# Local attention steps: GpSimd's products behind the normalising, v's projection ahead of the turns, the first maximum ahead of the outputs' low part

**Profile.** How to read it: one execution, slowest core, us unless ns; L and a number is a source line. 1 busy time by engine, 2 the same in 40 slices (tenths; PEclk the granted TensorE clock), 3 DMA queues, 4 the chain that set the end, 5 groups by cost and what they waited for, 6 DMA issues and landing times. The chain is left out here.

```text
span 2051.4 us, 44735 instructions
## 1 busy us (share of the span) xinstructions
PE 1802.6 (88%) x14144; PEld 1365.1 (67%) x14144; DVE 1481.5 (72%) x4494; ACT 1199.7 (58%) x2749; POOL 858.2 (42%) x862
## 2 busy tenths in 40 slices
PE   6669999999966999999978999599999999699976
PEld 5544444444425888888856888478888887588865
DVE  6457999999927999999964444499999997544423
ACT  3215888888865777777753333277777777333321
POOL 1001333333324555555524444355555554244432
PEclk9776999999988999999998999799999999899989
DMA  4752222333212101111013221201111110122128
GB/s 164 234 181 72 66 68 63 69 74 73 61 54 75 30 27 32 33 32 32 27 36 104 62 62 31 79 27 32 32 30 30 30 32 22 58 62 62 51 83 266
DMA packets 129388, 136.33 MB, mean 66 GB/s; under 512 B 13844, under 2 KB 112936, under 8 KB 129080
## 3 DMA queue, kind: packets, MB, share of 16 engines
q1 hardware_dynamic: 129208, 134.11, 22.4%
HBM read 87.32 MB, written 46.68 MB: 65 GB/s over the span
## 5 line engine op out<-in xcount | busy, mean ns | idle before, releaser
L815 ACT ACTIVATE prob<-ps_t 128x512 f32<-128x512 f32 x576 | 313.3, 598 | 77.2 <-PE ps_t L739 71.9
L1076 POOL TENSOR_TENSOR plain<-plain 128x512 f32<-128x512 f32 x128 | 164.3, 1284 | 381.2 <-DVE plain L1596 381.2
L1450 ACT ACTIVATE plain<-plain 128x256 f32<-128x256 f32 x512 | 254.8, 499 | 68.4 <-DVE plain L1609 66.0
L876 DVE CUSTOM_DVE_ANT_0 ps_s<-ps_s,causal 128x512 f32<-128x512 f32 (+3 forms) x512 | 235.1, 521 | 16.0 <-PE ps_s L700 9.6
L597 POOL TENSOR_SCALAR_AFFINE_SELECT prob<-prob 128x256 f32<-128x256 f32 x256 | 100.0, 409 | 305.9 <-ACT prob L815 305.8
L405 PE MATMUL l_ps_k<-wqkv_s,rounded 128*128 128x512 f32 x768 | 214.8, 415 | 11.6 <-DVE rounded L1568 11.6
L1619 DVE TENSOR_SCALAR plain<-plain 128x256 f32<-128x256 f32 x512 | 206.8, 446 | 9.1
L765 PE MATMUL ps_o<-prob,vs 128*32 128x256 f32 (+1 forms) x2816 | 192.8, 364 | 7.2 <-ACT sums L822 4.8
L1078 POOL TENSOR_TENSOR plain<-plain,l_minus_half 128x16 f32<-128x16 f32 x64 | 186.7, 2918 | 7.0
L882 DVE TENSOR_REDUCE minus_far<-ps_s 128x1 f32<-128x512 f32 x256 | 164.4, 685 | 28.3 <-PE ps_s L700 25.5
L1290 PE MATMUL l_ps_s<-ident,plain 128*128 128x128 f32 x1024 | 152.9, 283 | 34.0 <-DVE plain L1619 33.7
(11 more groups left out here) (145 smaller groups left out, 3695.9 us busy)
## 6 DMA issues: line engine op xcount, KB each, us to landing
q_parts<-shared SPq DMA_DIRECT2D x32, 256.0 KB
k_parts<-shared SPq DMA_DIRECT2D x32, 256.0 KB
qs<-q_parts SPq DMA_DIRECT2D x64, 128.0 KB, 2.9
ks<-k_parts SPq DMA_DIRECT2D x64, 128.0 KB, 3.1
plain<-layer_in SPq DMA_DIRECT2D x128, 64.0 KB, 1.9
plain<-layer_in SPq DMA_DIRECT2D x64, 128.0 KB, 2.2
layer_mid<-plain SPq DMA_DIRECT2D x64, 128.0 KB, 1.7
plain<-layer_mid SPq DMA_DIRECT2D x32, 256.0 KB, 5.0
```

The lines of the kernel that those rows point to most:

```text
L815: act.activation(buffer_of(j, n)[:, h], ps_t[:, bank_of("tile", n, h)], ACT.Exp).then_inc(p_ready, 1)
L876: ins = dve.tensor_tensor_reduce(made, made, causal[:, CHUNK - n:CHUNK], -1.0, -NEG, ALU.add, ALU.min, minus_max[half][:, h, t:t + 1])
L1076: pool.tensor_tensor(straight[:, s], straight[:, s], crossed[:, s], ALU.add).then_inc(added, 1)
L1450: ins = act.activation(prob[p][:, h2, :], prob[p][:, h2, :], ACT.Exp, bias=minus_max[:, h:h + 1], scale=-1.0, accum_out=row_sum[:, h:h + 1])
```

**Timings so far.**

| | before |
|---|---|
| time, median of 3 runs | 2045.23 us |
| the profiled execution: its time, its span | 2053.15 us, 2051.4 us |
| busy in the stretch 1500 to 1700 us (200 us, local steps) | TensorE 194.41, VectorE 183.14, ScalarE 148.37, GpSimd 113.58 us |
| granted TensorE clock in that stretch | 1.00 of full speed |
| VectorE, pair of normalising products (L1619), usual case in the timeline | 0.62 us |
| VectorE, maximum of 128x16 with 1e-24 (L1580) | 751 ns mean in 1300 to 1345 us |
| GpSimd, power (L1078) | 2918 ns mean, 64 times |
| GpSimd, products (L1084) | 1048 ns mean, 128 times |
| GpSimd, additions (L1076) | 1284 ns mean, 128 times |

**Computes.**

```python
h = shift_token(x)
q, k, v = jnp.split(h @ wqkv, 3, axis=-1)            # to heads
q, k = l2norm(q) * qs, l2norm(k) * ksc
q, k = rotary_xpos(q, k)
# per window of 128, with the window before it:
sim = jnp.einsum('bhwid,bhwjd->bhwij', bq, bk)
sim = jnp.where(mask, -jnp.finfo(sim.dtype).max, sim)
attn = jax.nn.softmax(sim, axis=-1)
out = jnp.einsum('bhwij,bhwjd->bhwid', attn, bv)
x = x + to_rows(out) @ wo
...                                                  # then layer norm and a gated MLP
```

**Patch.** In the local layers alone:

- GpSimd writes the sum of the rotation's halves into `unit` instead of `straight`, once the window before has been turned out of `unit`. The products with the inverse norms, now in place in `unit`, wait until all four pairs of probabilities of the window before are normalised (`p_ready`). VectorE may overwrite `straight` as soon as the sum was made.
- The maximum with 1e-24 is a `tensor_tensor` with a constant tile instead of a `tensor_scalar`.
- TensorE projects v before it turns keys and queries.
- ScalarE takes the input's high part of window t+2 before it copies keys and queries.
- VectorE takes the first pair's maxima before the outputs' low part.

```diff
--- before.py
+++ after.py
@@ -961,6 +961,7 @@
     mask_even = tensor(ctx, "mask_even", [P, 2, 2, P], BF16)
     mask_odd = tensor(ctx, "mask_odd", [P, 2, P], BF16)
     minus_half = tensor(ctx, "l_minus_half", [P, 2 * HL])
+    tiny = tensor(ctx, "l_tiny", [P, 2 * HL])
 
 
     hin = [plain.take(E) for _ in range(2)]
@@ -1062,7 +1063,8 @@
             pool.memset(own_mask[:], 0.0).then_inc(const_made, 1)
             pool.memset(before_mask[:], 0.0).then_inc(const_made, 1)
             pool.memset(minus_half[:], -0.5).then_inc(const_made, 1)
-            pool.wait_ge(const_made, 3)
+            pool.memset(tiny[:], 1e-24).then_inc(const_made, 1)
+            pool.wait_ge(const_made, 4)
             pool.affine_select(out=own_mask[:], in_=own_mask[:], compare_op=ALU.is_ge, fill=NEG, base=0,
                                pattern=[[-1, P]], channel_multiplier=1).then_inc(const_made, 1)
             pool.affine_select(out=before_mask[:], in_=before_mask[:], compare_op=ALU.is_ge, fill=NEG, base=0,
@@ -1073,15 +1075,17 @@
                 t = WINDOWS * l + 2 * i + j
                 for s in (1, 0):
                     pool.wait_ge(crossed_ready, 2 * t + 2 - s)
-                    pool.tensor_tensor(straight[:, s], straight[:, s], crossed[:, s], ALU.add).then_inc(added, 1)
+                    if not is_first(i, j):
+                        pool.wait_ge(k_turned if s else q_turned, t)
+                    pool.tensor_tensor(side(unit, s), straight[:, s], crossed[:, s], ALU.add).then_inc(added, 1)
                 pool.wait_ge(norm_ready, t + 1)
                 pool.tensor_tensor(rnorm, norm2, minus_half[:], ALU.pow).then_inc(r_ready, 1)
                 pool.wait_ge(added, 2 * t + 2)
                 pool.wait_ge(r_ready, t + 1)
+                if not is_window(i, j, 0, 1):
+                    pool.wait_ge(p_ready, PAIRS * t)
                 for s in (1, 0):
-                    if not is_first(i, j):
-                        pool.wait_ge(k_turned if s else q_turned, t)
-                    pool.tensor_tensor(side(unit, s), straight[:, s], side(rnorm, s).unsqueeze(2).broadcast_to([P, HL, DL]),
+                    pool.tensor_tensor(side(unit, s), side(unit, s), side(rnorm, s).unsqueeze(2).broadcast_to([P, HL, DL]),
                                        ALU.mult).then_inc(u_ready, 1)
 
             def inverse_deviation(l, i, j):
@@ -1314,9 +1318,9 @@
                          PAIRS).then_inc(y_made, 1)
 
             def step(l, i, j, before=True, next2=True, next3=True):
+                project_v(l, i, j)
                 turn_side(l, i, j, 1)
                 turn_side(l, i, j, 0)
-                project_v(l, i, j)
                 if before:
                     for p in range(PAIRS):
                         weighted(l, *away(i, j, -1), p)
@@ -1467,10 +1471,10 @@
                 act.activation(heads[:, HI].rearrange("p f n -> p (f n)"), ps_o[:], ACT.Copy).then_inc(o_hi, 1)
 
             def step(l, i, j, before=True, next2=True):
+                if next2:
+                    project(l, *away(i, j, 2))
                 keep_keys(l, i, j)
                 keep_queries(l, i, j)
-                if next2:
-                    project(l, *away(i, j, 2))
                 if before:
                     outputs_hi(l, *away(i, j, -1))
                 keep_values(l, i, j)
@@ -1577,7 +1581,7 @@
                 dve.tensor_reduce(side(norm2, s), side(square, s), AX.X, ALU.add).then_inc(norm_sum, 1)
                 if s == 0:
                     dve.wait_ge(norm_sum, 2 * t + 2)
-                    dve.tensor_scalar(norm2, norm2, 1e-24, None, ALU.max).then_inc(norm_ready, 1)
+                    dve.tensor_tensor(norm2, norm2, tiny[:], ALU.max).then_inc(norm_ready, 1)
 
             def rotate(l, i, j, s):
 
@@ -1586,7 +1590,7 @@
                 qk = ps_side[s][:].rearrange("p (h d) -> p h d", h=HL)
                 dve.wait_ge(sq_ready, n + 1)
                 if not is_first(i, j):
-                    dve.wait_ge(u_ready, n - 1)
+                    dve.wait_ge(added, n - 1)
                 half = DL // 2
                 cos = rotary[:, w, s, 0, :].unsqueeze(1).broadcast_to([P, HL, DL])
                 dve.tensor_tensor(straight[:, s], qk, cos, ALU.mult)
@@ -1637,9 +1641,9 @@
                 t = WINDOWS * l + 2 * i + j
                 if next2:
                     project(l, *away(i, j, 2))
+                maxima(l, i, j, 0)
                 if before:
                     outputs_lo(l, *away(i, j, -1))
-                maxima(l, i, j, 0)
                 maxima(l, i, j, 1)
                 maxima(l, i, j, 2)
                 normalise(t, 0)
@@ -1711,7 +1715,7 @@
                                       fres[j][:, 2 * half:2 * half + 2, :], ALU.add).then_inc(f_ready, 1)
 
 
-            dve.wait_ge(const_made, 5)
+            dve.wait_ge(const_made, 6)
             dve.memset(mask_even[:, 0, 1, :], NEG).then_inc(masks_made, 1)
             for g in range(2):
                 dve.tensor_copy(mask_even[:, g, 0, :], own_mask[:])
```

**Outcome.** New time over old: 1.0142, so slower.

The changed kernel took 2082.26 us, the median of 4 runs (2075.98 to 2090.2); the kernel before took 2041.93 us beside it (4 runs). The ratio is 1.0142 with a 95% interval of 1.0092 to 1.0192: by it the change made the kernel about 29 us slower (19 to 39 us); the two medians of four runs lie 40 us apart. The profiled execution of the changed kernel took 2075.98 us, its span is 2074.2 us, 22.8 us more than before.

A forecast was written before the change was run, and what follows sets the result against it. A loop through VectorE and TensorE bounds each of 64 local steps; 1.1 + 7.97 + 0.1 + 4.25 = 13.4 us, 0.1 to 0.2 us more a step, about +9 us in all: 2054 us, range 2030 to 2073 us.

The forecast's parts named there:

- The loop through VectorE and TensorE sets the step: Local steps: no engine alone fills the 13.29 us; a loop through VectorE's block, v's projection and the next scores does.
- The first normalising is held up by GpSimd's products: VectorE in local steps: first normalising takes 1.42 us, usually 0.62; moving the products behind it removes 0.80 us.
- VectorE's block begins, with the first maximum: Local steps: first maximum needs half the scores, so VectorE starts about 1.1 us after them instead of 0.75, adding 0.35 to 0.4.
- v starts 0.1 us after the rotation: TensorE: turns (0.79 us) enter the loop; v starts after 0.1 instead of 0.30 us, scores 4.2 to 4.3 instead of 3.47.
- The late products are covered by v's projection: Local steps: GpSimd's products, moved behind the normalising, run during v's projection and add nothing to the loop.
- The maximum with 1e-24 gets cheaper: VectorE: falls from 0.75 to some 0.2 us, but lies in slack of 0.94 us before the low part, saving nothing.
- The strongest way to the other side: Local steps: gaps swallow half the turns, first maximum starts at 1.0 us; step 12.9 us, kernel about 2023 us.

**Why the time went up, and what the prediction had of it.**

**The main cause.** A local step is one loop through TensorE and VectorE, and the change made two of its pieces longer while only one hold-up, of 0.80 us, was there to pay for them. Taking the first maximum ahead of the outputs' low part makes VectorE's work start 0.62 us later (1.37 instead of 0.75 us after the scores start). Projecting v ahead of the turns puts the turns into the loop: 0.90 us more from v to the scores, 0.24 us less before v. Against these 1.28 us stands the first normalising, which GpSimd's products had held up; it lost 0.80 us of its 1.42 (0.83 us for the whole block). The difference is 0.45 us a step, 13.29 to 13.74 us, in nearly all of the 64 steps.

The swap did not even bring the first maximum forward. In the kernel before, it also started 1.37 us after the scores (1555.16 to 1556.53), right behind the low part, which filled the time until then:

```profile
1556.53 0.42 DVE L1609 CUSTOM_DVE_ANT_0 plain<-l_ps_s,mask_odd 128x256 f32<-128x256 f32 x1
```

The number that shows it: with the two orders alone put into the kernel before, and GpSimd's products where they were, the step is also 13.74 us and the ratio 1.0107 (1.0044 to 1.0171). Neither the late products nor ScalarE's new order nor the new form of the maximum is in that kernel. Each order alone costs nothing that the runs can tell: 13.28 us and a ratio of 1.0022 (0.998 to 1.0064) with v ahead, 13.26 us and 1.0011 (0.9964 to 1.0057) with the first maximum ahead, since each shortens the same hold-up by about 0.65 us. That hold-up can be won back only once. With the low part first again in the changed kernel the loss is gone: 13.24 us, ratio 0.9965 (0.9924 to 1.0007).

Point by point:

- *A change of less than 1% likeliest (0.52), 2054 us, range 2030 to 2073; slower by over 1% with a chance of 0.28.* The direction of the forecast (+9 us) was right, the size was not: the median is 2082.26 us, above the range, and by the ratio the loss is 29 us or 1.4%, which counted from 2041.93 or 2045.23 us ends at 2071 or 2074 us, at the range's upper edge.
- *The loop through VectorE and TensorE sets the step.* Right. Its four pieces add up to the measured step in the kernel before, in the changed one and in four of the experiments.
- *The first normalising is held up by GpSimd's products and is freed of 0.80 us.* The hold-up is right: 1.42 us became 0.62, and the block 7.94 us against 7.97 forecast. Moving the products does free it: with them alone moved and both orders as before, the pair takes 0.62 us. But the step is then 13.61 us, since products, the queries' turn and v's projection stand in a row; and with the products unmoved and both orders changed the pair takes 0.62 us too, since they then end 0.25 us before it starts. So beside the two orders the moving bought nothing: the step is 13.74 us with it and without it.
- *VectorE's block begins, with the first maximum, about 1.1 us after the scores start.* This is the step that failed: the term was mis-sized most, as it is 1.37 us in every kernel with the first maximum ahead. I had taken half of the scores' 2.00 us and a little for the signal, and no row showed a maximum that early; in the trace of the kernel before it starts 1.37 us after the scores as well. The missing 0.27 us make 17 us over 64 steps, most of the error.
- *v starts 0.1 us after the rotation, the scores 4.2 to 4.3 us after v.* Nearly right: 0.06 and 4.37 us, together 0.08 us more than the middle of the forecast.
- *The late products are covered by v's projection.* Right: the products end at 1568.35 in the step whose turns start at 1569.05. With the turns put ahead of v again in the changed kernel they are not covered, and the step is 14.10 us.
- *The maximum with 1e-24 gets cheaper, about 0.2 us, and its saving buys nothing.* The size was wrong: it takes 1.12 us instead of 0.75. That it lies in VectorE's slack was right, so the error cost nothing: VectorE still waits 1.86 us for the scores after it.
- *The strongest way to the other side, 12.9 us a step.* It needed a first maximum 1.0 us after the scores and half of the turns swallowed by gaps. Neither came: the piece from v to the scores grew by 0.90 us, more than the turns' 0.79.

**What to carry to other kernels.**

Write the loop that sets a stage as a sum of pieces between named starts, and check that it adds up to the measured period before anything is moved; then ask of every change how each piece moves and where the other engines' work falls against it afterwards. A hold-up can hide the cost of one change, and not of the next: here each reordering was free alone, since the hold-up of 0.80 us shrank by what the reordering cost (0.62 and 0.66 us), and with both there was 0.45 us a step left to pay. On an engine that waits for two producers, take first the operand that is ready first: the low part was ready 0.75 us and the scores 1.37 us after the scores' start, and with the products out of the way taking them in the other order cost 0.5 us a step, with v ahead of the turns (13.74 against 13.24 us) and behind them (14.10 against 13.61 us).

**What the runs showed of the hardware.**

The maximum of two SBUF tiles of 128x16 on VectorE took 1124 ns on average in 1500 to 1680 us, against 756 ns as a `tensor_scalar` before. It started at 1569.98 beside GpSimd's two additions (1569.80 to 1572.29, so the first ends near 1571.05) and ended at 1571.10. In the changed kernel with the turns put ahead of v again, another case shows:

```profile
1557.09 2.52 POOL L1080 TENSOR_TENSOR plain<-plain 128x512 f32<-128x512 f32 x2
...
1558.74 0.90 DVE L1584 TENSOR_TENSOR plain<-plain,l_tiny 128x16 f32<-128x16 f32 x1
```

It ends at 1559.64, GpSimd's pair at 1559.61. So I take this `tensor_tensor` with both inputs in SBUF to be held up by GpSimd's operation just as the `tensor_scalar` is; no run shows it without one beside it. Meanwhile VectorE's rotation (L1596 of the changed kernel, one input in PSUM) took 0.68 us beside GpSimd's products, as it does before, and its sum of squares (L1581, one SBUF input) 0.68 us.

The Trainium skill, "SBUF — State Buffer", section "Who interferes with whom", states both halves: a VectorE instruction with two SBUF inputs contends with a GpSimd instruction that reads SBUF, and one with at most one SBUF input outside the two-port modes does not. This case's traces agree, with the 1.12, 0.90 and 0.68 us above; by that rule the new form of the maximum could not have escaped the additions. The same section says of VectorE in a two-port mode and GpSimd that whoever issues first holds the shared ports for the whole instruction. GpSimd's power, the raising of the sums of squares to -1/2, does not bear that out, and there the measurement decides, though spans on GpSimd are rough in the profile. In the first step of the kernel before, a normalising pair ran at its usual speed inside it:

```profile
643.03 3.08 POOL L1078 TENSOR_TENSOR plain<-plain,l_minus_half 128x16 f32<-128x16 f32 x1
645.45 0.62 DVE L1619 TENSOR_SCALAR plain<-plain 128x256 f32<-128x256 f32 x2
646.25 2.09 POOL L1084 TENSOR_TENSOR plain<-plain 128x512 f32<-128x512 f32 x2
646.87 1.62 DVE L1619 TENSOR_SCALAR plain<-plain 128x256 f32<-128x256 f32 x2
```

The pair beside the power takes 0.62 us, the next one, beside the products, 1.62 us. The power itself took 3.08 us here against 2.91 usually.

The other surprise is the 1.37 us from the start of the scores to the first maximum, the same in all kernels where it stands ahead of the low part, where 16 matmuls take 2.00 us and the maximum needs eight of them. The Trainium skill, "Perfetto Trace Analysis", section "Tensor Engine Instruction (MATMUL, LD_WEIGHTS)", says that the profiler estimates a matmul's end, and that the signal to the other engines comes after PSUM has acknowledged the write. No run here separates the two or shows what VectorE's own start adds, so how the 1.37 us divide stays open.
